# A selective scan on eight cores: rows of B spread four at a time, and another split of the PSUM banks

### What does this kernel compute?

```python
proj = u @ W_x.T
d_in, Bm, Cm = jnp.split(proj, [D_INNER, D_INNER + D_STATE], axis=-1)
delta = jax.nn.softplus(d_in @ W_dt.T + b_dt)
dA = jnp.exp(delta[..., None] * -jnp.exp(A_log))
dBu = delta[..., None] * Bm[:, :, None, :] * u[..., None]
def step(state, inp):
    dA_t, dBu_t, c_t = inp
    state = state * dA_t + dBu_t
    return (state, jnp.einsum('bdn,bn->bd', state, c_t))
# then: y = (ys + u * D) * silu(z), out-projection, layernorm, gated add;
# a feed-forward part of three hidden layers (512 wide);
# layer 2: a second, gated scan, and a mixture of 8 experts, 2 per token
```

### What was edited?

The rows of B lie in DRAM as one line per chunk, state after state. A transfer fetches the rows of four states for all partitions, in packets of 4 KB, into one of three buffers (before: one row in packets of 1 KB, into one of six). The decays have three PSUM banks (before: two), the spread row of C has one (before: two). The order tables of all five queues are other ones.

```diff
-SLOTS = 6
+SLOTS = 3
+GROUP = 4
...
-C_BANKS = (2, 3)
+DA_BANKS = (0, 1, 2)
+C_BANKS = (3,)
...
+def group(g):
+    return [len(NEAR) + g * GROUP + i for i in range(GROUP)]
...
-        b_sb = sb("b_sb", [P, SLOTS, TMAX])
+        b_sb = sb("b_sb", [P, SLOTS, GROUP * TMAX])
...
-        b_rows = nc.dram_tensor("b_rows", (NS, L), F32, kind="Internal").ap()
+        b_rows = nc.dram_tensor("b_rows", (1, NS * L), F32, kind="Internal").ap()
...
-            return bank[k % 2][:, 256 * d:256 * d + TICKS[k][3]]
+            return bank[DA_BANKS[k % len(DA_BANKS)]][:, 256 * d:256 * d + TICKS[k][3]]
...
                     elif kind == "b":
-                        k = step[1]
-                        c, n, t0, T = TICKS[k]
+                        g = step[1]
+                        c, n, t0, T = TICKS[group(g)[0]]
                         sp.wait_ge(b_rows_out[c], 16)
-                        q = far(k)
-                        if q >= SLOTS:
-                            sp.wait_ge(*done("dbu", k - SLOTS))
-                        sp.dma_start(b_sb[:, q % SLOTS, 0:T], b_rows[n:n + 1, t0:t0 + T].to_broadcast([P, T])).then_inc(
-                            b_full[q % SLOTS], 16)
+                        if g >= SLOTS:
+                            for k in group(g - SLOTS):
+                                sp.wait_ge(*done("dbu", k))
+                        at = NS * t0 + n * T
+                        sp.dma_start(b_sb[:, g % SLOTS, 0:GROUP * T],
+                                     b_rows[0:1, at:at + GROUP * T].to_broadcast([P, GROUP * T])).then_inc(
+                            b_full[g % SLOTS], 16)
...
-                    if k >= 2:
+                    if k >= len(DA_BANKS):
                         for i in range(ND):
-                            act.wait_ge(*done("sc", k - 2, i))
+                            act.wait_ge(*done("sc", k - len(DA_BANKS), i))
...
                     elif kind == "dbu":
-                        pool.wait_ge(b_full[q % SLOTS], 16 * (q // SLOTS + 1))
+                        pool.wait_ge(b_full[g % SLOTS], 16 * (g // SLOTS + 1))
```

The start of the `D` table, and a stretch of TensorE's:

```diff
-w.5 w.0 x.1 w.3 wm w.7 x.2 bout.0 w.4 b.0 b.1 b.3 w.6 x.3 b.2 w.1 b.4 b.6 b.5 b.7 bout.1 b.8 b.11 b.9 b.10 b.13
+w.0 w.1 x.1 x.2 w.3 x.3 w.4 bout.0 b.0 b.1 b.2 b.3 wm bout.1 b.5 b.4 w.5 w.6 b.6 bout.3 b.7 bout.2 w.2 b.8 b.9
...
-ys.20 up.0.2@5 gate.0.1@7 c.26 up.0.0@5 gate.0.0@6 ys.24 ys.26 up.0.1@6 c.28 ys.25 ys.22 h1.0.0@6 ys.23
+c.26 gate.0.1@7 c.27 ys.24 up.0.0@6 c.28 c.29 up.0.2@7 ys.27 ys.28 ys.25 ys.26 c.30 ys.30 up.0.1@6 ys.29
```

More of the change, by code:

```diff
@@ L84 @@
     "P": """
[L85 to L104, removed]
@@ L105 @@
-ao.3@2 tr.2.4@6 cen.3.4@2 lg.2@6 e1.2.0@1 e1.2.1@4 tr.3.4@2 e1.1.1@6 sw.1@2 lg.3@7 sw.2@3 e1.3.1@1 e1.3.0@6
-cb.2@3 cb.1@2 sw.3@6 cb.0@0 cb.3@6
+icen.0@5 wcf.1@6 wcf.0@7 modp@6 itr.0@5 dtf.0@6 conv.0.1@5 conv.0.0@7 icen.1@5 dtf.1@6 bc.0@7 dt.0.0@6 dt.0.1@5
+itr.1@7 conv.1.1@7 icen.2@5 conv.1.0@6 icen.3@7 c.0 bc.1@6 c.1 y0.0 c.2 dt.1.0@6 c.3 outf@7 ys.0 dt.1.1@6 c.4
+itr.2@5 itr.3@7 ys.2 c.5 ys.1 ys.3 ys.4 ys.5 c.6 conv.2.1@5 ys.6 c.7 conv.2.0@6 c.8 conv.3.0@7 c.9 c.10 ys.7
+ys.9 bc.2@5 ys.10 c.11 ys.8 dt.2.0@7 c.12 conv.3.1@5 ys.11 z.0.0@7 c.13 ys.12 c.14 dt.2.1@6 c.15 z.2.0@5 ys.14
@@ new lines @@
+c.16 c.17 ys.13 z.1.0@6 ys.15 c.18 mod2@7 bc.3@6 y0.1 turn.0@5 c.19 cen.0.0@5 c.20 ys.17 dt.3.0@7 c.21 ys.16
+ys.18 c.22 dt.3.1@5 tr.0.0@6 ys.21 c.23 ys.19 cen.0.1@6 ys.23 tr.0.1@6 ys.22 c.24 z.3.0@5 c.25 ys.20 gate.0.0@6
+c.26 gate.0.1@7 c.27 ys.24 up.0.0@6 c.28 c.29 up.0.2@7 ys.27 ys.28 ys.25 ys.26 c.30 ys.30 up.0.1@6 ys.29
+gate.0.3@5 gate.0.2@6 c.31 c.32 ys.31 c.33 up.0.3@5 y0.2 turn.1@6 c.34 ys.32 c.35 ys.33 cen.1.0@6 h1.0.1@7 c.36
+c.37 h1.0.3@6 c.38 ys.35 ys.37 ys.36 tr.1.0@6 c.39 ys.34 h1.0.2@7 c.40 h1.0.0@5 c.41 ys.38 ys.39 cen.1.1@6 c.42
@@ new lines @@
+ys.41 h2.0.1@5 c.43 h2.0.3@7 c.44 tr.1.1@6 ys.42 ys.43 ys.40 c.45 h2.0.0@5 c.46 h2.0.2@7 c.47 ys.44 ys.45 ys.46
+ys.47 c.48 down.0@7 gate.1.3@6 c.49 gate.1.0@5 y0.3 gate.1.1@7 gate.1.2@5 c.50 ys.48 up.1.2@7 up.1.1@5 c.51
+cen.0.2@6 ys.49 up.1.3@5 c.52 turn.2@7 up.1.0@5 cen.2.0@7 c.53 ys.52 h1.1.1@5 h1.1.0@6 ys.53 c.54 ys.50 tr.2.0@7
+ys.51 c.55 tr.0.2@6 h1.1.3@5 ys.54 c.56 ys.55 cen.2.1@7 c.57 h1.1.2@6 c.58 ys.57 ys.56 cen.0.3@5 c.59 ys.58
+h2.1.1@6 c.60 h2.1.3@7 c.61 ys.60 tr.2.1@1 ys.59 tr.0.3@5 ys.61 up.2.2@1 c.62 gate.2.2@5 up.2.1@2 gate.2.0@0
@@ new lines @@
+c.63 ys.62 gts.0@5 ys.63 up.2.3@3 up.2.0@0 gate.2.1@5 turn.3@4 gate.2.3@1 h2.1.0@5 cen.3.0@1 h2.1.2@3 h1.2.2@2
+tr.3.0@7 h1.2.0@6 cen.3.1@7 h1.2.1@1 ao.0@6 tr.3.1@7 h1.2.3@4 gate.3.2@2 gate.3.0@1 gate.3.1@4 gate.3.3@3
+h2.2.2@7 up.3.1@1 up.3.0@2 up.3.3@3 up.3.2@0 h2.2.1@5 h2.2.0@4 down.1@6 h1.3.0@2 h1.3.1@6 cen.0.4@2 cen.1.2@5
+h1.3.3@3 h1.3.2@0 tr.1.2@5 h2.2.3@1 h2.3.0@6 h2.3.2@7 h2.3.3@1 cen.1.3@5 h2.3.1@7 down.2@4 down.3@7 tr.1.3@5
+cen.2.2@2 cen.3.2@7 tr.0.4@5 gts.1@4 tr.3.2@7 tr.2.2@2 cen.3.3@7 cen.2.3@2 lg.0@4 e1.0.0@5 tr.3.3@7 tr.2.3@2
@@ L107 @@
+gts.3@7 gts.2@2 ao.1@5 cen.1.4@5 e1.0.1@2 tr.1.4@5 ao.3@7 lg.1@5 cen.3.4@7 ao.2@4 e1.1.1@5 cen.2.4@4 sw.0@2
+tr.3.4@7 e1.1.0@1 lg.3@7 e1.3.0@6 tr.2.4@4 sw.1@1 e1.3.1@7 lg.2@4 cb.0@5 e1.2.0@6 sw.3@4 cb.1@1 e1.2.1@6 sw.2@7
+cb.3@4 cb.2@7
 """,
     "A": """
-nega cond isq.0 imod.0 isq.1 wconv.1 inrm.1 isq.2 u.0.0 u.0.1 inrm.2 zs.0.0 bcf.0 imod.2 bch.0 imod.1 sexp.0
-sln.0 bcm.0 da.0.0 da.1.1 skip.0.0 da.1.0 da.0.1 u.1.1 u.2.1 u.1.0 da.2.0 da.2.1 skip.0.1 da.3.1 da.3.0 bcf.1
-ra.1.0 da.4.1 da.4.0 da.5.1 da.5.0 zs.1.0 zs.2.0 u.2.0 da.6.0 da.6.1 da.7.1 bch.1 da.7.0 isq.3 da.8.1 da.8.0
@@ L112 @@
[L112 to L126, removed]
@@ L127 @@
-g2.2.3 th.1 g2.3.0 g2.3.1 g2.3.3 m4.0 g2.3.2 sq.2.2 al.1 nrm.2.2 ash.1 m2.2 sq.3.2 sq.2.3 nrm.2.3 tt.0 m2.3 xp.2
-sq.3.3 th.2 al.2 ash.2 xp.3 sq.1.4 th.3 nrm.1.4 m4.1 sq.2.4 nrm.2.4 m4.2 eg.0.0 sq.3.4 tt.1 m4.3 tt.2 eg.1.0
-eg.2.0 eg.1.1 eg.2.1 eg.3.1 eg.0.1 eg.3.0 tt.3
+cond nega isq.0 wconv.1 imod.0 u.0.1 u.0.0 isq.1 bcf.0 inrm.1 bch.0 sexp.0 sln.0 imod.1 bcm.0 da.0.0 skip.0.1
+skip.0.0 da.0.1 da.2.0 da.2.1 da.1.1 da.1.0 u.1.1 u.1.0 da.4.0 da.4.1 isq.3 da.3.0 da.3.1 da.5.1 bcf.1 inrm.3
+bch.1 isq.2 da.5.0 ra.1.0 inrm.2 da.7.0 da.6.1 da.6.0 da.7.1 ra.1.1 imod.2 sexp.1 da.9.0 da.9.1 da.8.0 da.8.1
@@ new lines @@
+da.10.0 sln.1 imod.3 da.10.1 da.12.0 da.11.0 da.12.1 da.11.1 u.2.0 u.3.0 u.2.1 da.13.1 da.13.0 bcm.1 da.14.0
+bcf.2 da.14.1 skip.1.0 da.15.0 ra.2.0 da.15.1 da.16.0 da.16.1 da.17.0 da.17.1 zs.0.0 u.3.1 da.18.0 da.18.1
+skip.1.1 da.19.0 da.20.0 ra.2.1 da.20.1 da.19.1 da.21.1 da.21.0 zs.2.0 zs.1.0 sexp.2 ygc.0 da.22.1 bch.2 da.22.0
+sln.2 sq.0.0 da.23.0 bcf.3 da.23.1 da.25.0 nrm.0.0 da.25.1 da.24.0 ra.3.0 da.26.1 da.26.0 da.24.1 ra.3.1 sq.0.1
+da.28.1 da.28.0 nrm.0.1 sexp.3 da.29.1 da.29.0 da.27.0 da.27.1 bcm.2 m1.0 zs.3.0 si.0.1 si.0.0 da.30.1 da.30.0
@@ new lines @@
+da.32.1 da.32.0 da.31.1 da.31.0 skip.2.1 sln.3 da.33.1 da.33.0 da.34.0 bch.3 da.34.1 da.35.1 da.35.0 si.0.3
+si.0.2 skip.2.0 da.36.1 da.36.0 ygc.1 da.37.0 da.38.1 skip.3.0 da.38.0 da.37.1 skip.3.1 da.39.0 sq.1.0 da.39.1
+da.40.1 bcm.3 nrm.1.0 da.40.0 da.41.0 da.41.1 g1.0.3 g1.0.1 da.42.1 da.43.1 da.42.0 da.43.0 g1.0.2 g1.0.0
+da.44.1 da.44.0 sq.1.1 da.46.0 da.45.1 da.46.1 da.45.0 nrm.1.1 da.47.0 da.47.1 g2.0.1 g2.0.3 da.48.1 da.49.0
+da.48.0 da.49.1 da.50.1 da.50.0 g2.0.0 g2.0.2 m1.1 da.51.0 da.51.1 si.1.0 si.1.3 si.1.1 si.1.2 da.52.0 da.52.1
@@ new lines @@
+da.53.0 da.54.0 da.54.1 ygc.2 da.53.1 sq.0.2 da.55.1 da.55.0 sq.2.0 nrm.0.2 da.57.0 da.57.1 nrm.2.0 da.56.0
+da.56.1 g1.1.0 g1.1.1 da.58.0 da.58.1 da.59.0 m2.0 da.60.0 da.60.1 da.59.1 g1.1.3 sq.2.1 g1.1.2 da.61.1 da.61.0
+nrm.2.1 sq.0.3 da.62.1 da.62.0 da.63.1 da.63.0 nrm.0.3 m1.2 xp.0 si.2.2 si.2.0 th.0 si.2.1 ygc.3 si.2.3 ash.0
+sq.3.0 g2.1.1 g2.1.3 al.0 g1.2.0 sq.3.1 m1.3 g2.1.2 g1.2.2 g1.2.1 g1.2.3 si.3.3 si.3.2 si.3.0 g2.1.0 si.3.1
+g2.2.1 g1.3.0 sq.1.2 nrm.1.2 g1.3.2 g1.3.3 g1.3.1 g2.2.3 g2.2.2 g2.3.2 m2.1 sq.1.3 g2.2.0 g2.3.0 g2.3.3 sq.0.4
@@ L130 @@
+g2.3.1 nrm.0.4 nrm.1.3 xp.1 sq.2.2 sq.3.2 m4.0 th.1 nrm.2.2 m2.3 m2.2 sq.3.3 sq.2.3 ash.1 al.1 nrm.2.3 xp.3 xp.2
+eg.0.0 th.3 tt.0 th.2 ash.2 al.2 sq.1.4 nrm.1.4 m4.1 sq.3.4 eg.0.1 sq.2.4 m4.3 tt.1 nrm.2.4 eg.1.0 m4.2 eg.1.1
+tt.3 eg.3.1 eg.3.0 tt.2 eg.2.0 eg.2.1
 """,
     "V": """
-cdiag.0 nega2 cdiag.1 wconv.0 vin inrm.0 wdtx.0 wdtx.1 bcr.0 clip.0.1 clip.0.0 del.0.0 del.0.1 du.0 bcl.0 sc.0.0
-sc.0.1 sc.1.0 prod.0 sc.1.1 sc.2.0 sc.2.1 sc.3.0 sc.3.1 prod.1 sc.4.0 sc.4.1 sc.5.0 prod.3 prod.2 sc.5.1 prod.4
@@ L134 @@
[L134 to L148, removed]
@@ L149 @@
-nrm.3.2 msk.1 wt.0 qsc.1 hm.1 nrm.3.3 b2.2 x3.1 asc.2 msk.2 qsc.2 hm.2 al.3 b2.3 ash.3 x3.2 asc.3 msk.3 qsc.3
-hm.3 top1.1 x3.3 top2.1 top1.2 wt.1 nrm.3.4 top2.2 wt.2 we.0.0 we.2.0 we.1.0 we.2.1 top1.3 we.1.1 top2.3 wt.3
-we.0.1 we.3.0 we.3.1 x4.1 x4.2 x4.0 x4.3
+cdiag.1 nega2 cdiag.0 inrm.0 vin wdtx.0 wconv.0 wdtx.1 bcr.0 clip.0.0 clip.0.1 del.0.0 del.0.1 du.0 sc.2.0
+sc.2.1 sc.1.0 bcl.0 sc.1.1 sc.0.0 sc.0.1 prod.0 sc.4.0 prod.1 sc.4.1 sc.3.0 prod.2 sc.3.1 sc.5.0 prod.3 woutc
```

(61 more changed lines are left out.)

### What did one profiled run look like?

The page is one execution under the profiler, slowest core; times in us unless marked ns, Lnnn a source line. Parts: engine busy times, 40 slices in busy tenths (PEclk is TensorE's granted clock), DMA queues, the critical chain, the costliest instruction groups (busy, mean ns, idle before and its releaser), DMA issues. The chain is left out here.

```text
span 274.8 us, 4719 instructions; the slowest of 8 cores (265.6 to 274.8 us)
## 1 busy us (share of the span) xinstructions
PE 227.3 (83%) x1170; PEld 183.6 (67%) x1170; DVE 175.5 (64%) x355; ACT 195.1 (71%) x451; POOL 126.7 (46%) x175
## 2 busy tenths in 40 slices
PE   1779865887957759998958688999999999986995
PEld 1457643767746537786837467888888888864774
DVE  2300434979966997887969997989540200268894
ACT  4126964959883899998969999999638543677550
POOL 3111035859839987656598866751031200225200
PEclk9999995597797997999995999999999999999999
DMA  7860896561895103124132213200000000000002
GB/s 152 213 259 1 106 69 183 51 75 43 131 41 73 60 22 101 24 61 72 39 84 51 67 31 80 76 1 4 0 0 2 0 0 2 0 0 1 4 0 76
DMA packets 12970, 15.51 MB, mean 56 GB/s; under 512 B 1616, under 2 KB 11664, under 8 KB 12944
## 3 DMA queue, kind: packets, MB, share of 16 engines
q1 hardware_dynamic: 12512, 14.91, 28.9%
q10 hardware_dynamic: 432, 0.30, 0.4%
HBM read 14.62 MB, written 0.59 MB: 55 GB/s over the span
## 5 line engine op out<-in xcount | busy, mean ns | idle before, releaser
L922 POOL TENSOR_TENSOR state<-du,b_sb 128x512 f32<-128x512 f32 x64 | 80.7, 1271 | 40.9 <-DMA b_sb<-b_rows 26.0
L1074 DVE TENSOR_TENSOR_SCAN state<-bank,carry,state 128x256 f32<-128x256 f32 x96 | 66.3, 734 | 12.7 <-POOL state L922 7.9
L793 ACT ACTIVATE bank<-delta,neg_a 128x256 f32<-128x256 f32 x128 | 55.1, 468 | 14.6 <-DVE state L1074 13.7
L686 ACT ACT_TABLE_LOAD x37 | 47.5, 1283 | 2.8 <-issue 2.1
L1082 DVE TENSOR_TENSOR prod<-state,bank 128x512 f32<-128x512 f32 x64 | 41.7, 668 | 2.3 <-PE bank L579 2.1
L932 POOL TENSOR_TENSOR root<-ssq,minus_half 128x2 f32<-128x2 f32 x20 | 14.4, 718 | 62.2 <-ACT xn L690 62.2
L584 PE MATMUL bank<-C,prod 128*128 128x128 f32 x256 | 39.7, 296 | 1.5 <-DVE prod L1082 1.5
L584 PEld LDWEIGHTS bank<-C,prod 128*128 128x128 f32 x256 | 33.6, 155 | 5.2 <-DVE prod L1082 2.4
L480 PE MATMUL bank<-h,H 128*128 128x256 f32 x128 | 30.3, 383 | 1.6 <-ACT xn L697 1.0
L480 PE MATMUL bank<-hc,W 128*128 128x256 f32 x96 | 28.6, 416 | 2.6 <-ACT hc L815 1.3
L480 PE MATMUL bank<-g,H 128*128 128x256 f32 x128 | 30.3, 382 | 0.4 <-ACT hc L815 0.3
(11 more groups left out here) (141 smaller groups left out, 338.4 us busy)
## 6 DMA issues: line engine op xcount, KB each, us to landing
b_sb<-b_rows SPq DMA_DIRECT2D x64, 128.0 KB, 4.2
H<-in_h SPq DMA_DIRECT2D x4, 512.0 KB, 9.5
W<-in_w SPq DMA_DIRECT2D x2, 482.0 KB, 12.6
g<-in_wmod SPq DMA_DIRECT2D x1, 640.0 KB, 11.3
h<-in_prep SPq DMA_DIRECT2D x1, 512.0 KB, 7.5
W<-in_w SPq DMA_DIRECT2D x2, 256.0 KB, 9.3
out<-xr SPq DMA_DIRECT2D x4, 128.0 KB, 1.8
x_in<-in_x SPq DMA_DIRECT2D x3, 128.0 KB, 10.7
```

The source lines that it names most:

```text
L686: nc.scalar.preload_act_table_set(table[0])
L793: nc.scalar.activation(da_of(k, d), delta[:, d, t0:t0 + T], ACT.Exp, scale=neg_a[:, d * NS + n:d * NS + n + 1]).then_inc(mine(step), 1)
L922: last = nc.gpsimd.tensor_tensor(state[:, k % RING, :, 0:T], du[:, :, t0:t0 + T], b_sb[:, q % SLOTS, None, 0:T].to_broadcast([P, ND, T]), ...
L1074: last = nc.vector.tensor_tensor_scan(tile, da_of(k, d), tile, carry[:, n, d:d + 1] if c else 0.0, ALU.mult, ALU.add)
```

### What were the times without the change?

| | before |
|---|---|
| time, median of 3 runs | 278.29 us (278.25 to 279.41) |
| the profiled execution's own time | 276.6 us |
| its span on the slowest core (of 265.6 to 274.8) | 274.8 us |
| TensorE busy | 227.3 us (83%) |
| ScalarE busy | 195.1 us (71%) |
| VectorE busy | 175.5 us (64%) |
| GpSimd busy | 126.7 us (46%) |
| transfers of B rows, from issue to landing | 64, of 128 KB each, median 4.2 us |
| weight transfers of H | 4, of 512 KB each, median 9.5 us |
| granted TensorE clock, cores | 0.936 to 0.962 |

### Did it help?

Run time went down by 6.2%.

| | before | after |
|---|---|---|
| time, median | 278.27 us (277.18 to 279.41) | 261.08 us (260.79 to 269.57) |
| ratio | | 0.9378, 95% interval 0.933 to 0.9426 |
| span of the slowest core | 274.8 us | 259.2 us |
| TensorE busy | 227.3 us | 220.0 us |
| VectorE busy | 175.5 us | 174.8 us |

A forecast was written before the change was run, and what follows sets the result against it. It took the start of the scans, held up by late rows of B, as the bound, with TensorE's idle time deciding the end. Sum: 278.3 - 5.5 (idle time filled) + 1 (single C bank) = 273.8 us, range 266 to 281.5 us.

The forecast's parts named there:

- late rows bound the scans' start: First scans: GpSimd's first multiply began at 34.63 us; its waits for rows of B cost 17.7 us in all.
- the first group to land near the time of the first row: Transfer queue: four times as large, but about 1.9 MB of weights queued ahead against 3.2 MB, so no later landing.
- I put the scans' gain at about 8 us: Start of the scans: one landing feeds four ticks, the 2.96 and 4.25 us waits go; gain about 8 us.
- TensorE can fill 5 to 6 us of its 13.5 us: TensorE, from 40 us on: the scans' gain lets it fill 5 to 6 us of 13.5 us idle time.
- The third bank for decays: ScalarE: a third bank frees part of its 7.0 us of waiting for scans, mostly off the path.
- The charge of 1 us for the single bank for C: TensorE's selections of C: each waits for the product before, where 5.6 us of waits stand already; costs 1 us.
- The way to a slower kernel: VectorE waits for TensorE 0.15 us at each of 64 ticks, first group 3 us later; near 282 us; slower 0.25.

### Why the prediction had the direction right and the size wrong

**The main cause.** Rows of B that arrive in packets of 4 KB instead of 1 KB, four at a time, freed the scans. With the rows' side alone (groups and queue order) in the old kernel the time was 259.0 us, ratio 0.9375, against 0.9378 for the whole change. With only the packets cut back to 1 KB inside the same 16 transfers (and the rows laid in DRAM as before) the changed kernel took 286.2 us (in its profile, 269.6 to 279.0 us even on the six cores with a granted clock above 0.91). With the groups alone the ratio was 0.954; with the new queue order and room for twelve single rows, but no groups, it was 0.988. Whether the size of the packets or the rows' place in DRAM does it is not separated.

**That late rows bound the scans' start** was right. The prediction quoted three waits of GpSimd for rows, 10.51, 2.96 and 4.25 us. One is left, of 8.2 us. It expected the first group to land near the time of the first row, and there it was too careful: GpSimd's multiplies begin at 29.2 us in place of 34.6 us. With the groups at the old places in the queue they began at 34.3 us (mean of the eight cores; 33.0 us before), so the larger transfer did not come sooner by itself; the new queue order brought 3 us of it (29.8 us with groups, 29.9 us with single rows), and with the engines' new orders it was 27.1 us.

**"I put the scans' gain at about 8 us" is the step that failed.** The scans gained 23.7 us: they start 5.4 us earlier and the stage is 18.3 us shorter. The prediction added up waits up to 44 us and stopped, and gave the earlier start no term. The table of VectorE's waits for the whole scan stage held the right one: 17.9 us behind GpSimd's multiplies, of 25.7 us of idle time; 3.5 us and 6.2 us are left. It also read 1 KB rows as a matter of landing time at the start, and not as a load on the transfer engines that lasts through the stage: the queue's packets took 1271 us of the engines' time before and 800 us after, for the same bytes.

**"TensorE can fill 5 to 6 us of its 13.5 us" held nearly where it was said, and was the wrong place to stop.** From 40 to 90 us its idle time fell from 13.5 to 8.9 us, by 4.5 us. Over the whole scan stage it fell from 30.4 to 21.3 us, by 9.2 us, and the rest had no term. Nor had the clock: from 40 to 55 us it was granted 0.54 of full speed (the lower level, 1.2 GHz, is 0.50) after TensorE had stood idle from 40 to 42.5 us, and now 1.00. In the stage its busy time fell from 126.9 to 117.8 us, for 701 and 703 matmuls. Behind the scans part of this was lost again: 80.4 us busy in place of 74.9, and 9.3 us idle in place of 6.7. Over the span TensorE's idle time fell from 47.5 to 39.2 us and its busy time from 227.3 to 220.0 us, for the same 1170 matmuls: 8.3 + 7.3 = 15.6 us, the whole gain of the span. What counts is TensorE's time, as the prediction said, but busy time is part of it when the clock moves.

**The third bank for decays**, which no run changed alone, did not matter. With it and the new orders VectorE's wait for decays fell from 5.2 to 1.3 us, while it was 6.9 us with the rows' side alone. Banks and orders together end the scans 5.6 us earlier than the rows' side alone (last product at 168.8 against 174.4 us), but 89.7 us follow them against 82.2 us, and the time is 261.1 against 259.0 us, measured on different occasions: no gain is shown for them. Without the new rows the new banks and orders took 291.9 us beside 278.0 us (medians), with 50.1 us of GpSimd's time spent waiting for rows.

**The charge of 1 us for the single bank for C** was not measured by itself, as no run changed that bank alone; the waits say that it was small. TensorE's selections of C waited 12.7 us for products where they had waited 7.4 us, but VectorE waited for them only 2.7 us where it had been 2.1 us (0.6 us with the rows' side alone and two banks). The way to a slower kernel, 0.15 us for each of 64 ticks, asked for 9.6 us there, and for a first group 3 us late; it came 5.4 us sooner.

### What carries over to other kernels?

When one transfer queue feeds a pipeline all through a stage, add up the waits of the whole stage behind it, at every engine down the chain, and look at the share of time that its packets take beside the bytes they move: 28.9% at 56 GB/s was the sign here. Make the packets larger by laying the source out so that what is fetched together lies on end; fewer issues with the same small packets lost the gain. Judge new orders of the engines with and without the change they were made for: here they lost about 12 us without it (288.1 against 276.3 us) and gained nothing over it.
